# A selective scan in pieces of four states, decays and scan result in PSUM, one C product in four made by GpSimd

**Profiler page.** One profiled execution on the slowest core, in us unless ns is written; L12 is line 12 of the kernel. 1 busy time (PEld: TensorE's weight loads), 2 busy tenths in 40 slices (PEclk: granted clock), 3 DMA queues, 4 the chain that ended last, 5 costly groups with the idle time before them and its releaser, 6 DMA issues. The chain is left out here.

```text
span 1883.4 us, 23845 instructions
## 1 busy us (share of the span) xinstructions
PE 1614.0 (86%) x8390; PEld 1337.5 (71%) x8390; DVE 1033.1 (55%) x1683; ACT 760.6 (40%) x1524; POOL 688.1 (37%) x596
## 2 busy tenths in 40 slices
PE   7799999999998876888999999999999885255549
PEld 5578888888886656767788888888887674234438
DVE  5525555555556554464244444444445565999853
ACT  5434444444444423363343333343333444322163
POOL 4523443444443000153243433333333112488512
PEclk9999999999999987999999999999999986666869
DMA  7400110111020714182101011011020552000030
GB/s 266 141 29 18 40 40 12 45 39 39 11 78 12 226 64 179 50 290 90 62 17 40 12 51 40 11 45 45 11 84 11 169 167 90 0 0 1 0 82 12
DMA packets 74741, 123.29 MB, mean 65 GB/s; under 512 B 6709, under 2 KB 42709, under 8 KB 70570
## 3 DMA queue, kind: packets, MB, share of 16 engines
q1 hardware_dynamic: 74666, 122.31, 19.7%
HBM read 102.86 MB, written 19.43 MB: 65 GB/s over the span
## 5 line engine op out<-in xcount | busy, mean ns | idle before, releaser
L67 PE MATMUL x_c_kp<-x_w_hi,x_ct_hi 128*128 128x512 f32 x512 | 210.7, 411 | 11.9 <-POOL x_ct_lo L756 8.5
L67 PE MATMUL x_c_vp<-x_w_hi,x_ct_hi 128*128 128x512 f32 x512 | 211.8, 414 | 2.0 <-ACT x_c_vv L613 2.0
L762 POOL TENSOR_TENSOR x_c_krr<-x_c_kms,minus_half 128x4 f32<-128x4 f32 x128 | 128.9, 1007 | 229.9 <-DVE x_c_kms L671 229.9
L69 PE MATMUL x_c_kp<-x_w_hi,x_ct_lo 128*128 128x512 f32 x512 | 201.5, 394 | 0.0
L69 PE MATMUL x_c_vp<-x_w_hi,x_ct_lo 128*128 128x512 f32 x512 | 200.8, 392 | 0.0
L68 PE MATMUL x_c_kp<-x_w_lo,x_ct_hi 128*128 128x512 f32 x512 | 200.6, 392 | 0.0
L68 PE MATMUL x_c_vp<-x_w_lo,x_ct_hi 128*128 128x512 f32 x512 | 199.9, 390 | 0.0
L613 ACT ACTIVATE x_c_vv<-x_c_vp 128x512 f32<-128x512 f32 x128 | 76.5, 597 | 300.7 <-PE x_c_vp L69 300.7
L756 POOL TENSOR_TENSOR x_ct_lo<-x_ct_raw,x_ct_hi 128x512 fp32r<-128x512 f32 x62 | 79.5, 1282 | 306.8 <-ACT x_ct_hi L599 306.8
L1596 PE MATMUL sc_yp<-sc_h,ident 128*128 128x256 f32 x256 | 88.4, 522 | 112.3 <-DVE sc_h L1719 112.3
L1596 PEld LDWEIGHTS sc_yp<-sc_h,ident 128*128 128x128 f32 x256 | 68.6, 275 | 132.4 <-DVE sc_h L1719 77.2
(11 more groups left out here) (332 smaller groups left out, 3792.5 us busy)
## 6 DMA issues: line engine op xcount, KB each, us to landing
x_ct_raw<-ctxT SPq DMA_DIRECT2D x64, 256.0 KB, 3.2
x_o_raw<-wo SPq DMA_DIRECT2D x64, 256.0 KB, 6.1
x_q_raw<-wq SPq DMA_DIRECT2D x14, 1024.0 KB, 5.8
x_q_raw<-wkv SPq DMA_DIRECT2D x8, 1024.0 KB, 5.4
q_scratch<-x_ocur SPq DMA_DIRECT2D x32, 256.0 KB, 2.3
x_c_qcur<-q_scratch SPq DMA_DIRECT2D x16, 512.0 KB, 4.0
o_scratch<-x_ocur SPq DMA_DIRECT2D x16, 512.0 KB, 3.0
x_o_oraw<-o_scratch SPq DMA_DIRECT2D x32, 256.0 KB, 3.6
```

Source lines behind the costliest of these rows:

```text
L67: pe.matmul(out, a_hi, b_hi, start=first, stop=False)
L69: return pe.matmul(out, a_lo, b_hi, start=False, stop=last)
L762: pool.tensor_tensor(krr[:, j, :], kms[:, j, :], c.minus_half[:, 0:GRP], ALU.pow).then_inc(krr_done, 1)
```

**Timings so far.**

| | before |
|---|---|
| time, median of 3 (lowest to highest) | 1892.3 us (1885.99 to 1894.87) |
| span of the profiled execution | 1883.4 us |
| head of the scan stage, first operation of the norms to the first scan | 1568 to 1613.7 us of the span |
| first scan to the end of the stage | 1613.7 to 1789.0 us |
| in 1614 to 1789: VectorE, GpSimd, TensorE, ScalarE busy | 166.75, 120.10, 88.41, 41.78 us of 175 |
| behind it (output projection, octonion feed-forward) | 1789 to 1883 us |

**Computes.**

```python
# D = 1024 channels, N = 16 states, R = 32; u and gate come from hidden @ W_in.T, a causal conv and silu
dt, Bm, Cm = jnp.split(u @ Wx.T, [R, R + N], axis=-1)          # each RMS-normalised, with its own weights
delta = jax.nn.softplus(dt @ Wdt.T + dt_bias)

def step(state, xs):                                           # state: (batch, D, N)
    d_t, B_t, C_t, u_t = xs
    dA = jnp.exp(d_t[..., None] * A)
    state = dA * state + (d_t * u_t)[..., None] * B_t[:, None, :]
    y_t = jnp.einsum('bdn,bn->bd', state, C_t)
    return (state, y_t)

_, ys = jax.lax.scan(step, init, xs)
y = (ys + u * D_param) * jax.nn.silu(gate)
return y @ W_out.T
```

**Change tried.** The scan of a block is cut into four pieces of four states (1024 elements). The decays live in two PSUM tiles of one piece each, and the zeros at the first steps are written once, ahead of the blocks; ScalarE's activations leave them out. The first three pieces of a block are scanned into one PSUM tile `h`, which VectorE multiplies by C into SBUF (`hc`). The fourth piece is scanned into SBUF (`hs`) and multiplied by C by GpSimd, except in the last block. GpSimd's B products are made by pieces too. In the head, Abs, Exp and Ln run by pairs of blocks, one activation table is loaded ahead, B and C come back from DRAM in four pieces each, VectorE makes the first two pieces of x, and GpSimd starts behind all of the step sizes.

```diff
...
     W = 2 * TOK
+    PN = 4
+    PIECES = MN // PN
+    PW = PN * TOK
+    EARLY = 2
...
         ax = sb("mp_ax", [P, MC, TOK])
-        dA = sb("sc_dA", [P, 2, MN, TOK])
         x = sb("sc_x", [P, 2, MN, TOK])
-        h = sb("sc_h", [P, 2, MN, TOK])
+        hc = sb("sc_hc", [P, 2, MN, TOK])
+        hs = sb("sc_hs", [P, 2, PN, TOK])
         y1 = sb("sc_y1", [P, 2, TOK])
         y2 = sb("sc_y2", [P, 2, TOK])
-        par = ps("mp_par", [P, TT * MSP])
-        turn = ps("mp_turn", [MR, 2 * TOK])
-        dl = [ps(f"mp_dl{m}", [P, W]) for m in range(MC // 2)]
+        dA = [ps(f"sc_dA{i}", [P, PW]) for i in range(2)]
+        h = ps("sc_h", [P, PW])
         yp = [ps(f"sc_yp{i}", [P, TOK]) for i in range(2)]
+        par = h[:, 0:TT * MSP]
+        turn = h[0:MR, COLS:COLS + 2 * TOK]
+        dl = [dA[m // 2][:, m % 2 * W:(m % 2 + 1) * W] for m in range(MC // 2)]
...
-        dA_done, reset, x_done, x0_done, h_done, hc_done, y_ready, y1_done, y2_done, hi_done, lo_done = (
+        b_in = [sem(f"mp_b_in{q}") for q in range(PIECES)]
+        c_in = [sem(f"mp_c_in{q}") for q in range(PIECES)]
...
-            sp.dma_start(b_all[:], bc_dram[0:MN].unsqueeze(0).to_broadcast([P, MN, TOK])).then_inc(b_in, 16)
-            sp.dma_start(c_all[:], bc_dram[MN:].unsqueeze(0).to_broadcast([P, MN, TOK])).then_inc(c_in, 16)
+            for q in range(PIECES):
+                sp.dma_start(b_all[:, piece(q)],
+                             bc_dram[q * PN:(q + 1) * PN].unsqueeze(0).to_broadcast([P, PN, TOK])).then_inc(b_in[q], 16)
+                sp.dma_start(c_all[:, piece(q)],
+                             bc_dram[MN + q * PN:MN + (q + 1) * PN].unsqueeze(0).to_broadcast(
+                                 [P, PN, TOK])).then_inc(c_in[q], 16)
...
                 for n in range(MN):
-                    if n % HALF == 0:
-                        pe.wait_ge(hc_done, 2 * k + n // HALF + 1)
-                    last = pe.matmul(yp[k % 2][:], c.ident[:], h[:, k % 2, n, :], start=n == 0, stop=n == MN - 1)
+                    if n == LAST * PN and k < MC - 1:
+                        pe.wait_ge(hp_done, k + 1)
+                    elif n % PN == 0:
+                        pe.wait_ge(hc_done, LAST * k + n // PN + 1)
+                    last = pe.matmul(yp[k % 2][:], c.ident[:], hc[:, k % 2, n, :], start=n == 0, stop=n == MN - 1)
                 last.then_inc(y_ready, 1)
...
         def _(act):
+            act.preload_act_table_set("natural_log_exp_and_others")
             act.wait_ge(par_ready, 1)
-            act.activation(sq[:].rearrange("p t n -> p (t n)"), par[:], ACT.Square).then_inc(sq_done, 1)
+            act.activation(sq[:].rearrange("p t n -> p (t n)"), par, ACT.Square).then_inc(sq_done, 1)
             act.wait_ge(turn_ready, 1)
+            act.activation(bcT[:], turn[:, TOK:], ACT.Copy).then_inc(bcT_done, 1)
             act.activation(dtT[:], turn[:, 0:TOK], ACT.Copy).then_inc(dtT_done, 1)
-            act.activation(bcT[:], turn[:, TOK:], ACT.Copy).then_inc(bcT_done, 1)
 
             for m in range(MC // 2):
+                two = slice(2 * m, 2 * m + 2)
                 act.wait_ge(xb_done, 2 * m + 2)
-                act.activation(ax[:, 2 * m:2 * m + 2, :], delta[:, 2 * m:2 * m + 2, :], ACT.Abs).then_inc(ax_done, 1)
-            act.wait_ge(ax_done, MC // 2)
-            act.activation(ax[:], ax[:], ACT.Exp, scale=-1.0).then_inc(e_done, 1)
-            act.wait_ge(e_done, 1)
-            for m in range(MC // 2):
-                act.activation(ax[:, 2 * m:2 * m + 2, :], ax[:, 2 * m:2 * m + 2, :], ACT.Ln, bias=1.0).then_inc(l_done, 1)
+                act.activation(ax[:, two, :], delta[:, two, :], ACT.Abs).then_inc(ax_done, 1)
+                act.wait_ge(ax_done, m + 1)
+                act.activation(ax[:, two, :], ax[:, two, :], ACT.Exp, scale=-1.0).then_inc(e_done, 1)
+                act.wait_ge(e_done, m + 1)
+                act.activation(ax[:, two, :], ax[:, two, :], ACT.Ln, bias=1.0).then_inc(l_done, 1)
 
             def make_hi(k):
                 act.wait_ge(y2_done, k + 1)
                 act.activation(yT_hi[:, k, :], y2[:, k % 2], ACT.Copy).then_inc(hi_done, 1)
 
+            act.wait_ge(reset, 2)
             for k in range(MC):
                 act.wait_ge(d_done, k // 2 + 1)
-                if k >= 2:
-                    act.wait_ge(h_done, k - 1)
-                for n in range(MN):
-                    last = act.activation(dA[:, k % 2, n, :], delta[:, k, :], ACT.Exp, scale=A[:, k, n:n + 1])
-                last.then_inc(dA_done, 1)
-                if k >= 2:
-                    make_hi(k - 2)
-            make_hi(MC - 2)
+                src = delta[:, k, :].rearrange("p (b t) -> p b t", t=Q)[:, :, 1:]
+                for q in range(PIECES):
+                    at = PIECES * k + q
+                    if at >= 2:
+                        act.wait_ge(h_done, at - 1)
+                    for n in range(PN):
+                        dst = dA[at % 2][:, n * TOK:(n + 1) * TOK].rearrange("p (b t) -> p b t", t=Q)[:, :, 1:]
+                        last = act.activation(dst, src, ACT.Exp, scale=A[:, k, q * PN + n:q * PN + n + 1])
+                    last.then_inc(dA_done, 1)
+                if k:
+                    make_hi(k - 1)
             make_hi(MC - 1)
...
-            pool.wait_ge(b_in, 16)
+            def states(k):
+                pool.wait_ge(h_done, PIECES * k + LAST + 1)
+                if k == 0:
+                    pool.wait_ge(c_in[LAST], 16)
+                if k >= 2:
+                    pool.wait_ge(y_ready, k - 1)
+                pool.tensor_tensor(hc[:, k % 2, piece(LAST)], hs[:, k % 2], c_all[:, piece(LAST), :],
+                                   ALU.mult).then_inc(hp_done, 1)
+
+            pool.wait_ge(x0_done, EARLY)
+            pool.wait_ge(du_done, MC // 2)
             for k in range(MC):
-                pool.wait_ge(du_done, k // 2 + 1)
-                if k >= 2:
-                    pool.wait_ge(h_done, k - 1)
-                n = MN if k else HALF
-                pool.tensor_tensor(x[:, k % 2, 0:n, :], du[:, k, :].unsqueeze(1).to_broadcast([P, n, TOK]),
-                                   b_all[:, 0:n, :], ALU.mult).then_inc(x_done, 1)
+                for q in range(0 if k else EARLY, PIECES):
+                    if k == 0 or k == 1 and q < EARLY:
+                        pool.wait_ge(b_in[q], 16)
+                    if k >= 2:
+                        pool.wait_ge(h_done, PIECES * (k - 2) + q + 1)
+                    pool.tensor_tensor(x[:, k % 2, piece(q), :], du[:, k, :].unsqueeze(1).to_broadcast([P, PN, TOK]),
+                                       b_all[:, piece(q), :], ALU.mult).then_inc(x_done, 1)
                 if k >= 3:
                     make_lo(k - 3)
-            for k in range(MC - 3, MC):
-                make_lo(k)
+                if k >= 2:
+                    states(k - 2)
+            make_lo(MC - 3)
+            states(MC - 2)
+            make_lo(MC - 2)
+            make_lo(MC - 1)
...
-            for ch in range(MC):
-                dve.wait_ge(dl_ready, ch // 2 + 1)
-                dve.tensor_scalar(delta[:, ch, :], dl[ch // 2][:, ch % 2 * TOK:(ch % 2 + 1) * TOK],
-                                  dt_bias[:, ch:ch + 1], None, ALU.add).then_inc(xb_done, 1)
-
-            for m in range(MC // 2):
+
+            def biased(m):
+                dve.wait_ge(dl_ready, m + 1)
+                for ch in (2 * m, 2 * m + 1):
+                    dve.tensor_scalar(delta[:, ch, :], dl[m][:, ch % 2 * TOK:(ch % 2 + 1) * TOK],
+                                      dt_bias[:, ch:ch + 1], None, ALU.add).then_inc(xb_done, 1)
+
+            def steps(m):
                 two = slice(2 * m, 2 * m + 2)
                 dve.wait_ge(l_done, m + 1)
-                dve.wait_ge(ax_done, m + 1)
                 dve.scalar_tensor_tensor(out=delta[:, two, :], in0=delta[:, two, :], scalar=0.0, in1=ax[:, two, :],
                                          op0=ALU.max, op1=ALU.add).then_inc(d_done, 1)
                 dve.wait_ge(d_done, m + 1)
                 dve.tensor_tensor(du[:, two, :], delta[:, two, :], u[:, two, :], ALU.mult).then_inc(du_done, 1)
-            dve.wait_ge(b_in, 16)
+
+            def early(q):
+                dve.wait_ge(b_in[q], 16)
+                dve.tensor_tensor(x[:, 0, piece(q), :], du[:, 0, :].unsqueeze(1).to_broadcast([P, PN, TOK]),
+                                  b_all[:, piece(q), :], ALU.mult).then_inc(x0_done, 1)
+
+            biased(0)
+            biased(1)
+            steps(0)
+            biased(2)
             dve.wait_ge(du_done, 1)
-            dve.tensor_tensor(x[:, 0, HALF:, :], du[:, 0, :].unsqueeze(1).to_broadcast([P, MN - HALF, TOK]),
-                              b_all[:, HALF:, :], ALU.mult).then_inc(x0_done, 1)
-            dve.wait_ge(x0_done, 1)
-            dve.wait_ge(c_in, 16)
+            early(0)
+            biased(3)
+            dve.wait_ge(xb_done, MC)
```

(78 more changed lines are left out.)

**Predicted.** The prediction took the scan stage to be bound by VectorE and GpSimd taking turns. Ending that saves 50 us in the blocks, the head 17: together 67 off 1892.3, 1825 us, from 1808 to 1848.

**After the run.** The kernel now needs 3.7% less time.

| | before | after |
|---|---|---|
| time, median of 4 (lowest to highest) | 1893.28 us (1885.99 to 1894.87) | 1820.58 us (1819.38 to 1824.23) |
| ratio to the kernel before | | 0.9625, 95% interval 0.9603 to 0.9646 |
| span of the profiled execution | 1883.4 us | 1818.0 us |
| up to the first reduction of the scan stage's head | 1574.04 us | 1580.04 us |
| head: from there to the first scan | 39.66 us | 19.51 us |

The change is 72.7 us faster by the medians. The two profiled executions differ by 65.4: 20.2 in the head, 49.8 in the blocks, 1.5 behind, less 6.0 ahead of the stage, in code that the change does not touch. There the profiled execution of before was early; in the profiles of the changed kernel and of the four kernels of the experiments the head begins at 1578.07 to 1581.65 us. The three stages together are 71.5 us shorter, which is the 72.7 of the medians to within 1.2 us.

A forecast was written before the change was run, and what follows sets the result against it.

The forecast's parts named there:

- A block at 15.0 us: Scan stage, VectorE per block: scans 8.9, C products 3.7, finish 0.9, gaps 0.3, gate product's wait 1.2; GpSimd's 12.8 hides.
- All blocks and the end at 125 us: First scan to stage end: eight blocks at 15.0 with an end of about 5, against 175, 50 less.
- The head 17 us shorter: Scan stage's head: GpSimd kept off the step sizes, one table, B in pieces; first scan near 1597 instead of 1614.
- The third reason: Head: B coming in pieces, one of three reasons for a first scan 17 us earlier, without its own size.
- Together 67 us, 1825: Whole kernel: 50 us less from first scan to stage end and 17 less in the head, off 1892.3.
- The strongest case against: Blocks: a scan reading PSUM and SBUF still alternates with GpSimd; 26.3 us a block, 24 more over eight, 1897 us.
- The milder miss: Blocks: PSUM slows a scan to 3.0 us a piece, and the gain shrinks to 42.

**Why some 67 us were gained as forecast, and 5 more.**

**The main cause is where the decays and the scan result lie, not that the work is in pieces.** Before, VectorE's scan and C product read both inputs from SBUF, and so did GpSimd's products; the two engines took turns, and a block cost nearly the sum, 23.3 us. With both tiles in PSUM each long VectorE instruction reads at most one input from SBUF, and the engines run side by side: 14.8 us a block. With the pieces kept and both tiles put back into SBUF, the kernel took 1886.4 us instead of 1820.6, and the blocks 191.1 us instead of 125.5. With the decays alone put back it took 1861.5 us (168.6 us): of these 65.6 us the scan result's place is worth 22.5 with the decays in SBUF, the decays' place then 43.1. Of the 43.1, 8.6 are a longer wait for TensorE's sum in the second block (13.93 us against 5.31). The result alone in SBUF was not run, so the split holds in this order only. The pieces are no gain of their own: with all in SBUF a middle block took 23.6 us, as the old one did, and all blocks were 15.8 us longer than the old ones (175.3). They keep the tiles small: three PSUM tiles of 1024 elements stand for two SBUF tiles of 2 x 4096. Larger pieces were not tried.

The Trainium skill states the same rule: "SBUF — State Buffer", section "Who interferes with whom", says that a VectorE instruction with two SBUF inputs contends with a GpSimd instruction that reads SBUF, and one with at most one SBUF input, outside the modes that use both ports, does not. The traces agree: with two SBUF inputs a 1024-element scan beside GpSimd lasted up to 4.45 us, with one at most 2.30. The same page, section "SBUF: two separate sides", says that whichever starts first has the shared ports for the whole instruction and the other is blocked. Here a GpSimd piece whose row alone is 2.34 us long held VectorE back for 1.94.

Step by step:

- **A block at 15.0 us.** Measured 14.84 in the middle. The terms: scans 4 x 2.28 = 9.1 (forecast 8.9, taken as a quarter of the long scan each), products 3 x 1.22 = 3.7 (3.7), finish 0.9 and the hold of the gate product 0.9 (1.2 forecast); the rest is gaps. GpSimd's 5 x 2.34 + 0.72 = 12.4 (12.8 forecast) hid behind VectorE, and so did the decays on ScalarE, 1.64 a piece.
- **All blocks and the end at 125 us.** Measured 125.5, but by luck: errors of about 4 us either way cancel. The prediction let VectorE run through. In fact it stood 5.3 us in the second block, because GpSimd, starting late, had ten B pieces (products by B for four states) to make before the first C product, without which TensorE can't end the first block's sum. That made the second block 19.4 us, 4.4 over the forecast. In turn the first block, which has no finish of a block before it, took 13.3, the seventh, when GpSimd had only one B piece left and stood idle at the gate product, 13.9, the four between 59.4 instead of 60, and the eighth with the end 19.6 instead of 20: 3.8 under it.
- **The head 17 us shorter.** It was 20.2 shorter in the traces, so this term was 3 us too small. With the old head under the new blocks the kernel took 1836.4 us, 15.9 more by the medians. By the two traces 9.0 us of the head came from one table for Abs, Exp and Ln and from working by pairs of blocks, and 10.7 from keeping GpSimd out until the step sizes were done; 4.9 were given back as the wait in the second block. The third reason that the prediction gave, that B comes in pieces, was worth next to nothing: with B and C in pieces under the old head, the head lasted 39.2 us, and 39.7 before.
- **Together 67 us, 1825.** Measured 72.7 by the medians, 1820.6. By stages it is 20.2 in the head, 49.8 in the blocks and 1.5 behind them, 71.5 in all; the 1.5 stand in no term of the prediction, and no run explains them. Between the two profiled executions it is 65.4, as that of before was 6 us early ahead of the scan stage.
- **The strongest case against, that a scan with one input in PSUM still takes turns (1897 us).** It did not occur. The nearest run, with both tiles in SBUF, took 1886.4 us, so the loss was of the right kind. But a middle block was then 23.6 and not 26.3 us, as a GpSimd piece costs VectorE 1.94 us of waiting and not its whole length. The sum was also off: it took 23.3 us for each of the eight old blocks, and the seventh, beside which GpSimd made no B product, took 14.7 (1751.96 to 1766.63).
- **The milder miss, a scan slowed by PSUM.** It did not occur. A piece takes 2.29 us with the decays and the result in PSUM, and 2.28 with both in SBUF where nothing holds it up.

The C product given to GpSimd is a small part: with all four on VectorE a middle block took 16.05 us instead of 14.84, and the kernel 1827.5 us, 6.9 more by the medians and 5 by the ratios to the kernel before, whose intervals overlap.

**What to carry to other kernels.**

Where VectorE instructions with two SBUF inputs run beside GpSimd work on SBUF tensors, add their times, as an upper bound (here 26 us forecast for 23.6 measured); before moving work between them, count how many inputs of each VectorE instruction come from SBUF. If one of two can be produced in PSUM, by ScalarE as here, the sum becomes the larger of the two: 14.84 us here, with 12.4 us of GpSimd's work hidden. Cutting the work into pieces for that paid here, although the cutting itself did not. And when an engine is kept out of a head so that it doesn't hold up others, look at what it must then catch up on: here 5 of 20 us came back as a wait on its first result.

**What the runs showed of the hardware.**

- Writing to SBUF is not what clashes: the scan of the first block from PSUM decays into an SBUF tile took 2.28 us beside GpSimd, like that into PSUM (2.29).
- Under taking turns both engines' instructions look long (scan 4.21 for 2.28, C product 3.19 for 1.22, GpSimd piece 3.3 to 4.4 for 2.34), so with all in SBUF the busy shares of both rise (182 and 156 us of 191, against 113 and 91 of 125.5) though neither does more work.
- Changing ScalarE's table cost 1.31 us in the trace of the kernel with the old head: Abs ended at 1595.43, the load lasted 1.28, Exp began at 1596.74. The Trainium skill, "ScalarE: Activation LUTs", section "What ACT_TABLE_LOAD costs", gives about 1283 ns for the load, which agrees, and a drain of about 1380 ns beside it, which did not show here.
